# First attention's product of probabilities and values on array tiles of 64 rows by 128 columns

## The diff under test

The tiles of PV become 64 rows by 128 columns. One product takes all 128 elements of the head for one batch, so a pair of batches takes two products instead of four. The loops over `c` go; operands, type, banks, result and the order of the stages stay.

```diff
@@ pv
-                for pair, c, r in ((pair, c, r) for pair in range(PAIRS) for c in range(2) for r in range(2)):
-                    if i == 0 and pair == VT and c == 0 and r == 0:
+                for pair, r in ((pair, r) for pair in range(PAIRS) for r in range(2)):
+                    if i == 0 and pair == VT and r == 0:
                         pe.wait_ge(v_moved, (g + 1) * 2 * VT * 16)
-                    e = i * E + c * SLOT
                     rows = slice(SLOT * r, SLOT * r + S)
-                    mm = pe.matmul(b_z[SLOT * c:SLOT * (c + 1), r, pair * S:(pair + 1) * S],
-                                   v[rows, pair, e:e + SLOT], pT[rows, pair, 0:S], start=True, stop=True)
-                    if pair == PAIRS - 1 and c == 1:
+                    mm = pe.matmul(b_z[:, r, pair * S:(pair + 1) * S], v[rows, pair, i * E:(i + 1) * E],
+                                   pT[rows, pair, 0:S], start=True, stop=True)
+                    if pair == PAIRS - 1:
                         mm.then_inc(z_ready, 1)
@@ pv_unit
-                for slot, c, r in ((slot, c, r) for slot in range(PAIRS) for c in range(2) for r in range(2)):
-                    e = (2 * (u % 2) + slot // 4) * E + c * SLOT
+                for slot, r in ((slot, r) for slot in range(PAIRS) for r in range(2)):
+                    e = (2 * (u % 2) + slot // 4) * E
                     rows = slice(SLOT * r, SLOT * r + S)
-                    mm = pe.matmul(b_z[SLOT * c:SLOT * (c + 1), r, slot * S:(slot + 1) * S],
-                                   v[rows, 4 * (u // 2) + slot % 4, e:e + SLOT], pT[rows, slot, 0:S],
-                                   start=True, stop=True)
-                    if slot == PAIRS - 1 and c == 1:
+                    mm = pe.matmul(b_z[:, r, slot * S:(slot + 1) * S], v[rows, 4 * (u // 2) + slot % 4, e:e + E],
+                                   pT[rows, slot, 0:S], start=True, stop=True)
+                    if slot == PAIRS - 1:
                         mm.then_inc(z_ready, 1)
```

## The computation

```python
q = jnp.einsum('bsd,hed->bhse', x, W_Q)
k = jnp.einsum('bsd,hed->bhse', x, W_K)
v = jnp.einsum('bsd,hed->bhse', x, W_V)
scores = jnp.where(causal, -1e9, jnp.einsum('bhse,bhme->bhsm', q, k) * scale)
pattern = jax.nn.softmax(scores, axis=-1)
z = jnp.einsum('bhsm,bhme->bhse', pattern, v)      # the product that is changed
out = jnp.einsum('bhse,hde->bsd', z, W_O)
x = _layernorm(x + out)
x = _layernorm(x + cross_attention(x, ctx_512))    # 16 heads of 16 elements
x = _layernorm(x + mixture(x))                     # 8 experts of rank 64
```

## The kernel as it stood

| | before |
|---|---|
| time, median of 3 runs | 291.16 us (290.83 to 291.43) |
| the profiled execution's own time | 291.31 us |
| its span in the profile | 289.6 us |
| TensorE matmul busy (PE) | 278.1 us, 96%, x3340 |
| TensorE weight load busy (PEld) | 244.9 us, 85%, x3340 |
| VectorE / ScalarE / GpSimd busy | 151.8 / 150.8 / 93.4 us |
| TensorE on the chain that ended last | 83% |
| granted TensorE clock | 0.999 |

### Profiler output for the unedited kernel

The page is one execution under the profiler, slowest core; times in us unless marked ns, Lnnn a source line. Parts: engine busy times, 40 slices in busy tenths (PEclk is TensorE's granted clock), DMA queues, the critical chain, the costliest instruction groups (busy, mean ns, idle before and its releaser), DMA issues.

```text
span 289.6 us, 8034 instructions
## 1 busy us (share of the span) xinstructions
PE 278.1 (96%) x3340; PEld 244.9 (85%) x3340; DVE 151.8 (52%) x315; ACT 150.8 (52%) x306; POOL 93.4 (32%) x114
## 2 busy tenths in 40 slices
PE   8989899999999999999999999989999998999992
PEld 4768799889999988999998899988897867899992
DVE  3568477521244441115555021555789989566684
ACT  3574577541257754036775405525569965753243
POOL 7514136610126621022662003312112678321102
PEclk9999999999999999999999999999999999999999
DMA  7985000170000161000024100200000000000012
GB/s 189 255 276 204 14 2 5 60 249 16 2 2 2 40 244 30 14 0 2 2 75 149 25 8 1 75 2 0 2 2 3 2 2 2 0 3 0 2 37 91
DMA packets 9458, 15.15 MB, mean 52 GB/s; under 512 B 3600, under 2 KB 6416, under 8 KB 9424
## 3 DMA queue, kind: packets, MB, share of 16 engines
q1 hardware_dynamic: 9280, 14.53, 16.4%
q10 hardware_dynamic: 144, 0.13, 0.1%
HBM read 12.82 MB, written 0.92 MB: 47 GB/s over the span
## 4 chain that ended last, share of the span: by engine, by line
PE 83%; DMA 4%; SPq 4%; ACT 3%; DVE 3%; issue 2%; POOL 1%; POOLq 0%
PE b_qk L1143 28%; PE b_vo L1143 26%; PE b_st L1217 5%; PE b_z L1234 4%; DMA raw<-weights 3%; PE b_st L1143 3%; SPq L314 3%; PE b_st L1201 2%; PE b_z L1454 2%; PE b_st L1424 2%; PE b_qk L1414 2%; PE b_z L1250 2%; PE b_vo L1382 1%; PE b_z L1143 1%; PE b_vo L1483 1%
## 5 line engine op out<-in xcount | busy, mean ns | idle before, releaser
L507 ACT COPY qkT<-b_qk 128x448 f32<-128x448 f32 x64 | 34.0, 532 | 58.6 <-PE b_qk L1143 57.7
L390 POOL TENSOR_TENSOR w_l<-raw,w_h 128x256 fp32r<-128x256 f32 (+1 forms) x43 | 41.2, 974 | 49.6 <-ACT w_h L493 41.1
L1143 PE MATMUL b_qk<-xt_h,w_h 128*128 128x448 f32 x120 | 44.5, 371 | 0.0
L1143 PE MATMUL b_qk<-xt_l,w_h 128*128 128x448 f32 x120 | 43.7, 364 | 0.0
L1143 PE MATMUL b_qk<-xt_h,w_l 128*128 128x448 f32 x120 | 43.7, 364 | 0.0
L383 POOL TENSOR_TENSOR probs<-probs,rinv 120x448 f32<-120x448 f32 x16 | 15.1, 942 | 62.1 <-DVE rinv L828 62.1
L817 DVE TENSOR_TENSOR probs<-b_st,mask 120x448 f32<-120x448 f32 x16 | 10.0, 624 | 45.7 <-PE b_st L1217 45.7
L847 DVE TENSOR_TENSOR acc<-b_vo,acc 128x512 f32<-128x512 f32 (+1 forms) x16 | 10.0, 624 | 45.2 <-PE b_vo L1143 45.2
L1143 PE MATMUL b_vo<-w_h,z_h 128*128 128x256 f32 x112 | 31.8, 284 | 0.9 <-DVE z_l L839 0.9
L1143 PE MATMUL b_vo<-w_h,z_l 128*128 128x256 f32 x112 | 31.4, 280 | 0.0
L1143 PE MATMUL b_vo<-w_l,z_h 128*128 128x256 f32 x112 | 31.3, 280 | 0.0
(11 more groups left out here) (181 smaller groups left out, 607.0 us busy)
## 6 DMA issues: line engine op xcount, KB each, us to landing
raw<-weights SPq DMA_DIRECT2D x17, 512.0 KB, 4.6
acc<-x SPq DMA_DIRECT2D x1, 896.0 KB, 5.5
v<-v SPq DMA_DIRECT2D x56, 16.0 KB
raw<-weights SPq DMA_DIRECT2D x2, 384.0 KB, 8.6
out<-acc SPq DMA_DIRECT2D x3, 256.0 KB, 2.2
ctx_raw<-ctxT SPq DMA_DIRECT2D x2, 238.0 KB, 9.2
xraw<-xT SPq DMA_DIRECT2D x2, 224.0 KB, 3.6
xraw<-xT SPq DMA_DIRECT2D x1, 448.0 KB, 5.3
```

The source lines that it names most:

```text
L390: pool.tensor_tensor(cols(w_l), cols(raw), cols(w_h).bitcast(F32), ALU.subtract).then_inc(w_lo[m], 1)
L507: act.copy(dst[:, (n // 2) * HALF:(n // 2 + 1) * HALF], b_qk[n % 2][:, 0:HALF]).then_inc(qk_evac, 1)
L1143: last = pe.matmul(out_, a, b, start=(start and n == 0), stop=(stop and n == len(steps) - 1), **kw)
```

## Measured

Run time went up by 4.3%.

The changed kernel takes 303.53 us, median of 4 runs (303.39 to 304.02), beside 291.0 us before (290.64 to 291.43, 4 runs). The ratio is 1.0434, 95% interval 1.0400 to 1.0468: slower by 4.3%, or 12.5 us. The span of the profiled execution went from 289.6 to 302.3 us, at a granted clock of 1.0 both times. TensorE runs 512 products fewer (x2828 instead of x3340), and yet its busy time rose.

The account below looks back on a forecast made before the run. TensorE's gapless chain was taken to bound the kernel, with PV rounds becoming load-bound: fifteen stages at 0.78 us more add 11.7 us, the sixteenth mostly hidden, evacuation nothing, giving 302.9 us, range 297.5 to 306.

Parts of the forecast that it names:

- That a longer PV stage lengthens the kernel by as much: TensorE's chain runs through PV without a gap, so fifteen stages at 0.78 us more add 11.7 us.
- That one stage hides it: One of the sixteen PV stages hides most of its added 0.78 us, since its products wait for moved values anyway.
- That two loads on different rows go side by side: In a PV round of two products, both 128-column loads were expected to overlap, making the round load-bound at 103 to 116 ns.
- The size of a round: A PV round of two products takes 103 to 116 ns instead of 67.5 ns; at 116 ns a stage takes 1.86 us.
- The way to a faster kernel: PV loads hidden, 17 ns a product is issue: up to 0.3 us saved a stage, about 286.5 us; chance of faster 0.18.
- the later evacuation of z: After PV, it starts later but adds nothing, as 5 us of q and k precede the next PV's need for banks.

## Looking back

### Why the prediction was right

**The cause.** The PV products are bound by loading their stationary columns, not by their number and not by what streams through. With one row tile at a time, a product with a load of 128 float32 columns takes 102 to 103 ns, whether 28 or 56 columns move. The kernel before spread the columns of a head over two column tiles that loaded side by side: a round of four loads of 64 columns took 67.5 ns. The change puts both halves through one load of twice the width. It halves the count of products and lengthens each pair of batches from 67.5 to 120.6 ns. Cutting only the stationary columns of the changed kernel from 128 to 96 brought the stage from 1.93 to 1.50 us; cutting only the moving columns from 56 to 28 left it at 1.90 us.

| stationary columns of a product | tiles side by side | ns a pair of batches |
|---|---|---|
| 48 | 4 | 0.93 us / 16 = 58.1 |
| 64 | 4 | 1.08 us / 16 = 67.5 |
| 96 | 2 | 1.50 us / 16 = 93.8 |
| 128 | 2 | 1.93 us / 16 = 120.6 |

From 64 columns up it is 53.1 ns for 64 more, 0.83 ns a column, which at 2.4 GHz is two cycles. The Trainium skill, "TensorE: Matmul & The Clock Gate", section "LDWEIGHTS (loading the stationary operand)", gives a load as its columns divided by 1.2 in ns, whatever the rows; an estimate from it for 128 columns is 106.7 ns. The trace agrees in the slope of 0.83 ns a column, and nearly in the 102 to 103 ns of a product with one row tile at a time.

**That a longer PV stage lengthens the kernel by as much**, because TensorE's chain goes through it without a gap, held. Fifteen stages at 0.85 us are 12.75 us, and the span grew by 12.7 us.

**That one stage hides it** held. The first PV had stood still 0.93 us for values that a DMA moves, and the product after it starts at 33.23 us instead of 33.22 us. How much is hidden depends on when the stage begins, here 31.28 us instead of 30.98 us. In two further runs with 128 stationary columns in this stage it began at 30.09 and 30.27 us and still stood 0.60 and 0.62 us.

**That two loads on different rows go side by side** held, and was the step on which the size hung. With the products of one row half first and those of the other half after them, the same 32 products took 3.31 instead of 1.93 us, and the kernel 342.71 instead of 303.53 us. From 96 to 128 stationary columns the record of one load grew from 162 to 188 ns, by 26 ns, and the pair of batches from 93.8 to 120.6 ns, by 27 ns and not by twice 26, so the two loads overlap. In the order of the change the second product costs 120.6 - 103.4 = 17 ns more; what these 17 ns are was not isolated. The Trainium skill, "TensorEngine Tiling (Array Packing)", section "Key Properties", says that different tiles can load and multiply in parallel. The order by row halves shows it for the two row halves, 3.31 beside 1.93 us.

**The size of a round** was the term a little too small. The forecast took 103 to 116 ns for a round, read from products on the full array, and 1.86 us a stage; it is 120.6 ns and 1.93 us. So the forecast gave the fifteen stages 11.7 us more, and they took 12.75 us more. That it came this close is partly luck, as neither of the two figures was one load. The 116 ns were 0.93 us from the first of eight logit loads to a load of what follows, while the same eight products hold 0.79 to 0.80 us of the chain, 99 to 100 ns each. The 103 ns were those of transposes, which also stream 120 columns and whose load records are only 137 ns long. With 103 ns for the round the forecast would have been 8.5 us more than before instead of the measured 12.5 us. The trace of the kernel before held the right size: a load record of 135 ns at the 64 columns of PV and of 188 ns at the 128 columns of q and k, 53 ns more, and 67.5 + 53 = 120.5 ns a pair.

```profile
L1234 PEld LDWEIGHTS b_z<-pT,v x768: 129/135/135, 31.0 to 155.1; 56*64 56x64 f32 x192
L1143 PEld LDWEIGHTS b_qk<-xt_h,w_h 128*128 128x128 f32 x120 | 22.5, 188 | 2.0
L1201 PEld LDWEIGHTS b_st<-ident,probs x64: 134/137/138, 29.3 to 207.3; 120*120 120x120 f32 x64
```

**The way to a faster kernel** that the forecast gave a chance, that the 17 ns a product of before were issue and half the instructions would help, fell. The kernel before with 48 instead of 64 stationary columns runs its 64 products at 14.5 ns each, so there was no issue limit at 17 ns to be lifted.

**That the later evacuation of z**, the copy of the PV result out of PSUM, **adds nothing** held: 15 x 0.85 us leaves no rest.

### What to carry to other kernels

Count loaded columns in each tile, not instructions: with 56 moving columns in float32, a wider stationary operand costs 0.83 ns a column once it is above 64, and two column tiles of 64 columns did the same work in 67.5 ns instead of 120.6 ns a pair. Keep the products of different row tiles in turn, since the same loads in runs of one row tile took 103.4 instead of 60.3 ns a product. Merging products could help where their number is the limit; no run here shows such a case. Cut one size at a time on the chip to see which it is.

### What the runs showed that was not expected

With PV stages that ran one row tile at a time, the granted clock fell in stretches from full (2.4 GHz) to the lower level (1.2 GHz, shown as 0.50, as from 157 to 160 us with 56 moving columns), mostly behind such stages and in part within them. The clock was 0.942 over the run with 56 moving columns and 0.901 over the one with 28, against 1.0 in the changed kernel, and TensorE was busy without a gap in the records (3.31 of 3.31 us) in a stage before such a fall. Behind two of these stages the 24 products of q and k took 6.67 us at 0.74 and 7.79 us at 0.62 instead of 5.15 us. Of the 37.3 us that the span grew by the order of the row tiles, 21.1 us are the longer stages, and most of the other 16.2 us go with the clock. The order by row halves is not the only way to it: with 96 stationary columns and the row tiles in turn, the q and k products behind the first PV stage, which had stood 0.62 us, ran once at 0.74. What exactly makes the clock fall was not isolated; a busy matmul row did not keep it up.

Four tiles of 64 by 64 with 48 stationary columns took a product every 14.5 ns. What binds there, below the slope of 0.83 ns a column, was not tried.
